# Moving the second half's delta and du off VectorE in a selective scan, and the first half's normalisation behind it

### What does this kernel compute?

```python
# B, L, DX = 4, 256, 256; DI, DS = 256, 16; E, K = 8 experts, best 2
def ssm(hidden, z):                       # hidden = ctx, z = layernorm(x)
    u = silu(conv4(in_proj_w @ hidden) + conv_b)
    dt_lo, Bm, Cm = split(x_proj_w @ u)
    delta = softplus(dt_proj_w @ dt_lo + dt_proj_b)
    A = -exp(A_log)
    for t in range(L):
        state = state * exp(delta[t] * A) + (delta[t] * u[t]) * Bm[t]
        y[t] = state @ Cm[t]
    return (y + D * u) * silu(z)

x2 = x + tanh(g_xattn) * ssm(ctx, layernorm(x))
xn = layernorm(x2)
top_w, top_i = top_k(xn @ gate_w, 2)
out = x2 + tanh(g_ffn) * sum_k softmax(top_w)[k] * (silu(xn @ w0[e]) * (xn @ w1[e])) @ wo[e]
```

### Which lines change?

For the second half (c = 2, 3) delta is ln + (relu - rest). Before, GpSimd subtracted, VectorE added, and VectorE multiplied by u. After, TensorE sums the three terms in PSUM by matmuls with the identity and the negative identity after steps 14 and 17, ScalarE copies the sum to delta at steps 20 and 23, and GpSimd multiplies by u ahead of its steps 22 and 25. Turning x, the base logits, the adds of x and of the gated output all come 7 steps later (the second adds of x 5), the router's products at 57 and its logits at 60. The square root and the normalisation of the first half, and VectorE's reciprocal for them, move behind the scan, and the store of its normalised rows behind loads of WO.

```diff
-TURN_X_AT, X_OUT_AT, BASE_AT, BASE_OUT_AT = (17, 29), (22, 34), (23, 35), (28, 40)
-ADD_X_AT, ADD_GZ_AT, X2_OUT_AT = ((41, 42), (56, 57)), (43, 44), 49
-ROUTER_AT, LOGITS_AT, STATS_AT, RSTD_AT, ROOT_AT = 50, 53, (50, 51, 52), 55, 54
-NORM_AT = (57, 59)
+SUM_AT, DELTA_AT, DU_AT = (14, 17), (20, 23), (22, 25)
+TURN_X_AT, X_OUT_AT, BASE_AT, BASE_OUT_AT = (24, 36), (29, 41), (30, 42), (35, 47)
+ADD_X_AT, ADD_GZ_AT, X2_OUT_AT = ((48, 49), (61, 62)), (50, 51), (55, 56)
+ROUTER_AT, LOGITS_AT, STATS_AT = 57, 60, (56, 57, 59)
...
-            store_rows(0)
+            store_x2(0)
             sp.wait_ge(exp_done, NT)
             sp.wait_ge(dbu_done, NT)
             load_WO(0)
             load_WO(1)
             sp.wait_ge(hc_done, NT)
             load_WO(3)
+            store_rows(0)
             sp.wait_ge(x2_ps, NQ * QB)
             load_WO(2)
             store_rows(1)
+            store_x2(1)
...
+            def drive_input(c):
+                pool.wait_ge(delta_copied, c - 1)
+                pool.wait_ge(u_ok, 2 * NQ)
+                pool.tensor_tensor(du[c], delta[c], u[:, c // 2, c % 2, :], ALU.mult).then_inc(du_pool, 1)
...
-            times_C(0, 10)
-            softplus_base(2)
-            times_C(10, 11)
-            softplus_base(3)
-            times_C(11, NT)
+            times_C(0, DU_AT[0])
+            drive_input(2)
+            times_C(DU_AT[0], DU_AT[1])
+            drive_input(3)
+            times_C(DU_AT[1], NT)
...
+            def delta_out(c):
+                act.wait_ge(delta_ps, c - 1)
+                act.activation(delta[c], DRAW[c], ACT.Copy).then_inc(delta_copied, 1)
...
-            decay(13, ROOT_AT)
-            root(0)
-            act.preload_act_table_set("natural_log_exp_and_others")
-            decay(ROOT_AT, NORM_AT[0])
-            normed((0, 1))
-            decay(NORM_AT[0], NORM_AT[1])
-            normed((2, 3))
-            decay(NORM_AT[1], NT)
+            decay(13, NT)
             act.wait_ge(exp_done, NT)
             act.activation(scratch[:, :], std[0:1, 0, 0:1], ACT.Sqrt).then_inc(table_set, 1)
+            root(0)
             act.wait_ge(b_ps, NT // 2)
             act.wait_ge(c_ps, NT // 2)
-            for i in range(len(SPLIT_AT), DVE_SPLITS[1]):
+            for i in range(len(SPLIT_AT), len(SPLIT_AT) + 2):
                 upper(i)
-            x2_out(1)
+            normed(range(QBLK))
+            for i in range(len(SPLIT_AT) + 2, DVE_SPLITS[1]):
+                upper(i)
+            x2_out(2)
+            x2_out(3)
...
+            def delta_sum(c):
+
+                pe.wait_ge(rest_ok, c + 1)
+                pe.wait_ge(neg_ok, 2)
+                pe.matmul(DRAW[c], ident[:, :], sp_relu[c], start=True, stop=False)
+                pe.matmul(DRAW[c], neg_id[:, :], sp_rest[c], start=False, stop=False)
+                pe.wait_ge(sp_ln_ok, c + 1)
+                pe.matmul(DRAW[c], ident[:, :], sp_ln[c], start=False, stop=True).then_inc(delta_ps, 1)
...
-            through(0, TURN_X_AT[0] + 1)
+            through(0, SUM_AT[0] + 1)
+            delta_sum(2)
+            through(SUM_AT[0] + 1, SUM_AT[1] + 1)
+            delta_sum(3)
+            through(SUM_AT[1] + 1, TURN_X_AT[0] + 1)
             turn_x(0)
...
-            through(11, 14)
-            delta_and_du(dve, 2)
-            through(14, 16)
-            delta_and_du(dve, 3)
-            through(16, GATE_AT[0])
+            through(11, GATE_AT[0])
...
-            through(LOGITS_AT, RSTD_AT)
+            through(LOGITS_AT, NT)
             normed(0)
-            through(RSTD_AT, NT)
             best_two(0)
```

More of the change, by code:

```diff
@@ L132, in build @@
         vec_rows = sb("vec_rows", [6, P])
+        neg_id = sb("neg_id", [P, P])
         gates = sb("gates", [P, 2])
@@ L248, in build @@
         delta_ok, du_ok = sem("delta_ok"), sem("du_ok")
+        delta_ps, delta_copied, du_pool = map(sem, ("delta_ps", "delta_copied", "du_pool"))
         dec_clear, b_ps, c_ps, c_ok = sem("dec_clear"), sem("b_ps"), sem("c_ps"), sem("c_ok")
@@ L263, in build @@
         gap_ok, cols_ok, table_set = sem("gap_ok"), sem("cols_ok"), sem("table_set")
+        neg_ok = sem("neg_ok")
         x_in = [sem("x_in0"), sem("x_in1")]
@@ L319, in store_rows, with store_x2 @@
                              xn[:, q * QBLK:(q + 1) * QBLK, :]).then_inc(x_stored, 16)
+            def store_x2(q):
                 sp.wait_ge(x2_ok, (q + 1) * QB)
@@ L368, in _ @@
                       allow_small_or_imprecise_dtypes=True).then_inc(consts, 1)
+            pool.memset(neg_id[:, :], 0.0).then_inc(neg_ok, 1)
+            pool.wait_ge(neg_ok, 1)
+            pool.affine_select(out=neg_id[:, :], in_=neg_id[:, :], compare_op=ALU.not_equal, fill=-1.0, base=0,
+                               pattern=[[-1, P]], channel_multiplier=1).then_inc(neg_ok, 1)
             def softplus_base(c):
@@ L454, in normed, with x2_out @@
                                    scale=rstd[:, 1, i:i + 1]).then_inc(xn_ok, 1)
[L456 to L460, removed]
+            def x2_out(b):
+                act.wait_ge(x2_ps, b + 1)
+                act.activation(xs[:, 2 * b:2 * b + 2, :].rearrange("p t d -> p (t d)"), PZ[b % QB][:, :], ACT.Copy).then_inc(x2_ok, 1)
+            def delta_out(c):
+                act.wait_ge(delta_ps, c - 1)
+                act.activation(delta[c], DRAW[c], ACT.Copy).then_inc(delta_copied, 1)
             def x_out(q):
@@ L539, in decay @@
                         base_out(BASE_OUT_AT.index(n))
-                    if n == X2_OUT_AT:
-                        x2_out(0)
+                    if n in DELTA_AT:
+                        delta_out(2 + DELTA_AT.index(n))
+                    if n in X2_OUT_AT:
+                        x2_out(X2_OUT_AT.index(n))
                     if n in SPLIT_AT:
@@ L545, in decay @@
                         if SPLITS[SPLIT_AT.index(n)] == (0, 0, 0):
-                            act.wait_ge(delta_ok, 2 * NQ)
+                            act.wait_ge(delta_copied, 2)
                             act.wait_ge(one_plus, 2 * NQ)
@@ L553, in decay @@
                         act.activation(C_rep[:, pair % C_RING, :], BCR[(pair + 1) % 2], ACT.Copy).then_inc(c_ok, 1)
-                    act.wait_ge(delta_ok, 2 * q + h + 1)
+                    act.wait_ge(delta_copied if q else delta_ok, h + 1)
                     if n >= 2:
@@ L777, in turn_x @@
                 else:
-                    pe.wait_ge(delta_ok, 2 * NQ)
+                    pe.wait_ge(delta_copied, 2)
                 for k in range(2):
@@ L1081, in drive @@
                 dve.wait_ge(b_ps, pair + 1)
-                dve.wait_ge(du_ok, 2 * q + h + 1)
+                dve.wait_ge(du_pool if q else du_ok, h + 1)
                 if n >= RING:
```

### Where does the old version spend its time?

The page is one execution under the profiler, slowest core; times in us unless marked ns, Lnnn a source line. Parts: engine busy times, 40 slices in busy tenths (PEclk is TensorE's granted clock), DMA queues, the critical chain, the costliest instruction groups (busy, mean ns, idle before and its releaser), DMA issues.

```text
span 321.2 us, 4598 instructions
## 1 busy us (share of the span) xinstructions
PE 266.5 (83%) x1127; PEld 176.6 (55%) x1128; DVE 237.3 (74%) x427; ACT 181.2 (56%) x335; POOL 178.4 (56%) x157
## 2 busy tenths in 40 slices
PE   3967578667888998967899398999999999999960
PEld 3522133222443354424436185898898898998950
DVE  2765998999999999986997992656557556556540
ACT  2396488644766766673772651545645646546540
POOL 4000339987999899854896032164464554554331
PEclk9997559968999999987799955999999999999997
DMA  7699200000000000000249521032423323324212
GB/s 193 215 382 387 91 1 0 0 3 0 0 1 0 2 1 0 0 0 3 100 133 334 183 63 41 17 46 54 67 37 61 61 39 63 54 44 65 33 21 31
DMA packets 18911, 22.70 MB, mean 71 GB/s; under 512 B 2624, under 2 KB 14062, under 8 KB 18894
## 3 DMA queue, kind: packets, MB, share of 16 engines
q1 hardware_dynamic: 13312, 16.39, 14.9%
q0 software_dynamic: 4416, 6.03, 11.6%
q10 hardware_dynamic: 1166, 0.08, 0.2%
HBM read 17.38 MB, written 5.11 MB: 70 GB/s over the span
## 4 chain that ended last, share of the span: by engine, by line
PE 56%; DVE 15%; POOL 10%; issue 9%; ACT 5%; DMA 3%; POOLq 1%; SPq 0%; DVEq 0%; ACTq 0%
PE PD L909 10%; PE PU L909 10%; PE PZ L945 10%; POOL hC L387 9%; PE PY L761 8%; PE PY L931 3%; DMA xs<-in_x 3%; DVE states L1091 2%; DVE states L1085 2%; DVE W_lo L1182 2%; PE PY L720 2%; PE PU L743 2%; PE PZ L902 1%; PE PU L750 1%; PE PU L886 1%
## 5 line engine op out<-in xcount | busy, mean ns | idle before, releaser
L387 POOL TENSOR_TENSOR hC<-states,WO 128x512 f32<-128x512 f32 x64 | 82.0, 1292 | 25.2 <-PE PY L761 15.0
L761 PE MATMUL PY<-hC,ident 128*128 128x512 f32 x128 | 73.6, 659 | 6.1 <-POOL hC L387 5.7
L1091 DVE TENSOR_TENSOR_SCAN states<-PD,states 128x512 f32<-128x512 f32 x64 | 77.7, 1215 | 0.9 <-ACT PD L557 0.8
L422 POOL DMA_INDIRECT out<-lg,y_at x23 | 36.4, 1584 | 54.8 <-ACT lg L652 52.0
L557 ACT ACTIVATE PD<-WO,Aneg 128x510 f32<-128x510 f32 x64 | 43.9, 689 | 24.0 <-DVE states L1091 19.6
L1333 DVE TENSOR_TENSOR WO_lo<-WO,WO_hi 128x512 fp32r<-128x512 f32 x46 | 29.7, 688 | 34.5 <-ACT WO_hi L645 33.8
L645 ACT ACTIVATE WO_hi<-WO 128x512 fp32r x46 | 26.5, 624 | 48.4 <-PE PZ L945 46.7
L1085 DVE TENSOR_TENSOR states<-PU,WO 128x512 f32<-128x512 f32 x64 | 42.9, 672 | 1.7 <-POOL hC L387 1.6
L409 POOL DMA_INDIRECT hC<-x_rows,x_at x23 | 23.2, 1011 | 28.2 <-DVE x_at L1303 14.8
L761 PEld LDWEIGHTS PY<-hC,ident 128*128 128x128 f32 x128 | 24.1, 204 | 21.7 <-POOL hC L387 15.5
L750 PE MATMUL PU<-BC,sel 128*128 128x512 f32 x32 | 18.9, 590 | 15.6 <-DVE states L1085 15.6
(11 more groups left out here) (218 smaller groups left out, 510.1 us busy)
## 6 DMA issues: line engine op xcount, KB each, us to landing
W<-in_L_ffn_w SPq DMA_DIRECT2D x16, 512.0 KB, 10.9
WO<-in_L_ffn_wo SPq DMA_DIRECT2D x8, 512.0 KB, 5.9
xs<-in_x SPq DMA_DIRECT2D x1, 1024.0 KB, 8.2
x_rows<-u SPq DMA_DIRECT2D x2, 512.0 KB, 3.3
out<-xs SPq DMA_DIRECT2D x2, 512.0 KB, 4.2
early<-in_ctx SPq DMA_DIRECT2D x1, 512.0 KB, 4.3
hC<-x_rows,x_at POOLq DMA_INDIRECT x23, 2.8
out<-lg,y_at POOLq DMA_INDIRECT x23, 3.8
```

The source lines that it names most:

```text
L387: pool.tensor_tensor(hC[:, n % 2, :], states[:, n % RING, :], C_rep[:, pair % C_RING, :], ALU.mult).then_inc(hc_done, 1)
L422: pool.indirect_dma_start(out=out, out_offset=bass.IndirectOffsetOnAxis(ap=y_at[:, s:s + 1], axis=0), in_=y_tile[s % 2], in_offset=None, c ...
L761: pe.matmul(PY[:, h, :], ident[:, :], hC[:, n % 2, :], start=False, stop=(m == DS - 1)).then_inc(y_done, 1)
L1091: dve.tensor_tensor_scan(states[:, n % RING, :], DEC[n % 2], states[:, n % RING, :], 0.0, ALU.mult, ALU.add).then_inc(scan_done, 1)
```

### How long did it take before?

| | us |
|---|---|
| median of three runs | 326.35 |
| the profiled execution's own time | 322.93 |
| its span | 321.2 |
| scan, first to last step, of the span | 39.9 to 167 |
| expert tiles | 194 to the end |

### What was expected?

The prediction took the scan's steps to be shared by VectorE, GpSimd and TensorE, none with much to spare. Gains of 3.5 and 1.5 less 0.8 us made 4.2 us, so 326.35 becomes about 322.2 us, range 317.8 to 326.3.

### What happened to the run time?

Change in run time: -2.7%.

The changed kernel took 314.52 us (median of four runs, 311.97 to 316.63) beside 325.2 us for the kernel before. The 325.2 us is the median of four runs, one more than the 326.35 us above rests on. The ratio is 0.9726, with a 95% interval of 0.9678 to 0.9774: 8.9 us off 325.2. The other 2.6 us lie outside the two profiled executions, and no trace shows where.

What follows compares the result with a forecast made beforehand.

Steps and rivals of the forecast that it cites:

- VectorE's two additions and products cost 5.3 us: In the scan: the second half's four VectorE operations leave scans 4.7 and 4.0 us apart, not 1.7, costing 5.3 us.
- I count 3.5 us gained: In the scan: of the 5.3 us taken off VectorE, 3.5 us return, since GpSimd and TensorE have little room.
- GpSimd's trade of two subtractions for two products: In the scan: GpSimd's swap of operations is even, but its work already fills 1.7 us a step.
- TensorE's six added matmuls: In the scan: six more matmuls of the sum's size cost TensorE about 6 us inside some ten steps.
- 1.5 us off the wait of 4.1 us: At the router: VectorE's wait for its products, triggered by its own drive three steps ahead, shrinks by 1.5 us.
- ScalarE no longer loads a table twice there: At the router's wait: ScalarE is rid of two table loads, part of the 1.5 us gain.
- 0.8 us back: Late adds of x meet the last three sums and moved work lies behind the scan: 0.8 us lost.
- The way to the slower side: TensorE's slow rate and GpSimd's buffer waits make added matmuls cost about 10 us against 5 saved: 329 us, within 2%.

### Why was the prediction wrong: it put the gain in the wrong place?

The main cause of the measured 0.9726 is the new spacing of the first half's output, statistics and router around TensorE's spread of C, with the square root out of the scan. The last 14 scan steps fell from 33.2 to 27.8 us, 5.35 of the 6.3 us between the two profiled spans. The changed kernel with only the old spacing put back had 31.8 us there and a ratio of 0.9941, so the spacing is worth 4.0 of the 5.35 us. The kernel before with only this spacing, six steps early, and the normalisation moved had 28.0 us and 0.9837; with the normalisation moved and the old spacing it had 34.0 us and 0.9961.

TensorE's clock has a smaller part in it. With the old spacing put back the clock was full at the router, as in the changed kernel, and the 4.0 us stand between those two; two of its executions at a mean granted clock of 0.929 took 319.67 and 320.25 us, where one of the changed kernel at 0.930 took 311.97 us. In the kernel before, the clock behind TensorE's idle time was 0.67 on average from 142.2 to 147.3 us, and the router's products took 2.24 us instead of 1.85. That belongs to the other 1.3 us of the 5.35.

The prediction was 322.2 us, in a range of 317.8 to 326.3, and within 2% as the likeliest case: 4.2 us gained, added up from 3.5 for the offload, 1.5 for the router's wait and 0.8 back. The time was 314.52 us, faster by over 2%. The direction was right. The step that failed is the second term, 1.5 us for the wait for the router's products: that stretch gave 5.35 us.

- **"VectorE's two additions and products cost 5.3 us": right as a size.** The steps of 4.7 and 4.0 us became 1.71 us each. About half of the cost was contention with GpSimd: the first addition took 1.40 us and its product 1.64 us beside a running GpSimd product, where the same two operations of the first half's second channel block, ahead of the scan, took 0.68 and 0.69 us. At those durations all four would take 2.7 us. From the timeline of the kernel before:

```profile
37.29 0.68 DVE L299 TENSOR_TENSOR WO<-early 128x512 f32<-128x512 f32 x1
...
38.00 0.69 DVE L301 TENSOR_TENSOR WO<-WO,u 128x512 f32<-128x512 f32 x1
...
65.64 2.95 POOL L387 TENSOR_TENSOR hC<-states,WO 128x512 f32<-128x512 f32 x2
66.06 1.40 DVE L299 TENSOR_TENSOR WO<-early 128x512 f32<-128x512 f32 x1
...
67.49 1.64 DVE L301 TENSOR_TENSOR WO<-WO,u 128x512 f32<-128x512 f32 x1
```

  The Trainium skill, "SBUF — State Buffer", section "Who interferes with whom", says that a VectorE operation of two tensors with both inputs in SBUF contends with GpSimd's reads. By that rule drives, which read one input from PSUM, don't wait; the trace agrees, with 0.66 to 0.69 us for a drive beside GpSimd's products.
- **"I count 3.5 us gained" from them: too much.** Steps 13 to 30 got 1.4 us shorter. The reason given for a discount, that GpSimd and TensorE have no room, was right; it was taken too low. Steps 20 to 29 gave 3.9 us back in VectorE's waits for TensorE, ScalarE and GpSimd. The prediction also called GpSimd's trade of two subtractions for two products even. That holds in busy time, but du now stands at steps 22 and 25, just when GpSimd is behind TensorE's late sums. TensorE's six added matmuls, put at about 6 us, would be 6.9 us at the 1.15 us that the trace before has for a sum; they took about 5.2 us.
- **"1.5 us off the wait of 4.1 us": the step that failed.** The wait fell by 3.0 us to 1.15 us. The drive of VectorE that triggers TensorE's chain was named rightly, three steps ahead of the step behind which TensorE has the products. Not seen was that it stood only one scan ahead of the read of the logits, that the variance stood ahead of that drive and made TensorE idle 2.9 us first (1.5 us after the change), and that the wait is only part of that stretch. The two copies of x at one step and the variance cost VectorE further time. With the old spacing put back in the changed kernel these cost 1.7 and 0.9 us, and the logits 1.4 us. The variance's 0.9 us is a wait for GpSimd: its last operation took 1.11 us beside a running GpSimd product and 0.17 us in the changed kernel.
- **"ScalarE no longer loads a table twice there", counted on the gaining side: not by itself.** Taking the loads out alone gave 0.9961 (0.9905 to 1.0016) and a wait of 4.98 us. They do matter once the variance moves: with the variance alone one step later the ratio was 1.0032, since TensorE then waited 2.42 us for a copy behind the second load.
- **"0.8 us back" for the late adds of x and the work behind the scan: not seen.** From step 62 to the end the changed kernel took 156.06 us and the kernel before 156.51. The kernel before with the normalisation moved alone took 157.15 us there, so this work may cost 0.6 us that something else makes up.
- **The way to the slower side** (TensorE at the slow rate under the delta sums and again in the last steps, 10 us lost against 5 us saved): its clock was 1.00 from 56 to 154 us, so the first part never came. It fell at the last sums, to 0.55 from 154.4 to 160 us, where GpSimd waited 3.04 us for one of them, and the stretch behind step 62 was no longer for it. By the prediction's own figures this would have ended at 331 us and not at the 329 given, still within 2%.

What stays open: how the spacing's gain divides between its three parts when each is tried alone (it was split by step lengths; the logits two steps later alone gave 0.9887, the variance one step later alone 1.0032), where the 2.6 us lie by which the ratio's gain exceeds that of the two profiled spans, and whether the offload's 1.4 us is also what the runs gain, as the ratios with and without it, 0.9726 and 0.9793, have overlapping intervals.

### What carries over to other kernels?

Between engines that work their queues in order, find the instruction that triggers the other engine's next chain, and put side work behind it rather than ahead, unless a third engine's queue waits for that side work (here ScalarE's square root waited for the variance, and TensorE then for ScalarE, 2.42 us). Then put the read of the chain's result at least that chain's length later. Work taken off a busy engine pays only as far as its receivers have room in those very steps: 5.3 us off VectorE gave 1.4 us here. When a schedule shifts as a block, test the spacing and the place apart.

### What did the runs show that was not expected?

- A small VectorE operation can be held by a running GpSimd product. The variance's last operation, an addition of 128x4, took 1.11 us and ended at 141.47 us in the kernel before, where GpSimd's products ended at 141.45 us; with GpSimd idle it took 0.17 us in the changed kernel. The Trainium skill, "SBUF — State Buffer", section "Who interferes with whom", counts this kind of operation (a tensor and a constant) among those that can take both of VectorE's ports, where its operands allow it, and then contend with GpSimd. The trace agrees with it by these two durations.
- TensorE's clock did not do the same after equal idle times. After 2.94 us of idle time that ended at 140.23 us its mean was 0.53 in the kernel before with the normalisation moved (products 3.42 us). After 2.93 us that ended at 151.63 us it stayed at 1.00 in the changed kernel with the old spacing (products 1.85 us) and fell only later, to 0.50 from 158 to 162 us, the lower of its two levels. What set the moment was not tried. It moves the wait for the logits between 2.5 and 5 us. The two stretches, first of the one kernel, then of the other (columns: stretch, length, busy time and instructions of PE, PEld, DVE, ACT, POOL, then clock and DMA; PEld is TensorE's weight load):

```profile
140.20:146.20 6.00, 5.97 (x21) 4.78 (x22) 1.02 (x2) 1.77 (x3) 2.48 (x2) 0.53 0.00 0
```

```profile
151.60:155.20 3.60, 3.57 (x21) 2.77 (x22) 1.07 (x2) 1.26 (x2) 2.07 (x2) 1.00 0.02 5
```
